# Attention: the far bias as one pass of four column groups per batch, the value round behind it

**Profiler page.** One profiled execution on the slowest core, in us unless ns is written; L12 is line 12 of the kernel. 1 busy time (PEld: TensorE's weight loads), 2 busy tenths in 40 slices (PEclk: granted clock), 3 DMA queues, 4 the chain that ended last, 5 costly groups with the idle time before them and its releaser, 6 DMA issues. The chain is left out here.

```text
span 2528.0 us, 42212 instructions
## 1 busy us (share of the span) xinstructions
PE 2368.9 (94%) x14291; PEld 1517.5 (60%) x14291; DVE 1926.6 (76%) x4358; ACT 1425.1 (56%) x2608; POOL 1045.5 (41%) x1030
## 2 busy tenths in 40 slices
PE   8999999999999999899999997999999999997992
PEld 4433333333333333577777775888888776886771
DVE  3888888888888881556666657999999989895356
ACT  3466666666666666435555536666566766644320
POOL 3412211211122111100001004999999877996354
PEclk9999999999999999999999998999999999998996
DMA  8644333333443301200000001111111221225694
GB/s 252 180 79 85 73 60 61 61 61 71 75 89 66 61 32 69 62 11 19 24 26 17 9 18 43 63 59 54 63 56 54 94 101 55 72 74 169 213 284 152
DMA packets 117325, 200.20 MB, mean 79 GB/s; under 512 B 16644, under 2 KB 75064, under 8 KB 113912
## 3 DMA queue, kind: packets, MB, share of 16 engines
q1 hardware_dynamic: 89880, 160.28, 24.6%
q10 hardware_dynamic: 21088, 20.45, 2.4%
q0 software_dynamic: 6144, 16.79, 2.1%
HBM read 114.18 MB, written 78.79 MB: 76 GB/s over the span
## 5 line engine op out<-in xcount | busy, mean ns | idle before, releaser
L628 ACT ACTIVATE ssm_in_dt<-att_s 128x512 f32<-128x512 f32 (+3 forms) x1280 | 598.4, 536 | 288.7 <-PE att_s L535 156.7
L535 PE MATMUL att_s<-att_qs,att_ks 49*128 49x512 f32 (+3 forms) x1280 | 457.8, 426 | 25.6 <-ACT ssm_in_dt L628 20.7
L522 PE MATMUL att_s<-att_ks,att_qs 49*128 49x512 f32 (+3 forms) x1280 | 448.0, 427 | 9.1 <-DVE att_qs L707 5.1
L535 PEld LDWEIGHTS att_s<-att_qs,att_ks 49*128 49x128 f32 x1280 | 210.4, 184 | 380.4 <-ACT ssm_in_dt L628 313.0
L1941 PE MATMUL ssm_ps<-ssm_hi,ssm_halves 128*128 128x512 f32 x1024 | 407.2, 398 | 14.4 <-DVE ssm_lo L2399 7.1
L1942 PE MATMUL ssm_ps<-ssm_lo,ssm_halves 128*128 128x512 f32 x1024 | 401.5, 392 | 0.0
L1943 PE MATMUL ssm_ps<-ssm_hi,ssm_halves 128*128 128x512 f32 x1024 | 401.3, 392 | 0.0
L2332 POOL TENSOR_TENSOR ssm_cc<-ssm_cc,ssm_h 128x512 f32<-128x512 f32 x256 | 332.5, 1299 | 75.8 <-DVE ssm_h L2428 67.2
L2341 POOL TENSOR_TENSOR ssm_out_z<-ssm_out_z,ssm_cc 128x512 f32<-128x512 f32 x256 | 339.0, 1324 | 0.1
L446 POOL TENSOR_SCALAR_AFFINE_SELECT ssm_in_dt<-ssm_in_dt 128x256 f32<-128x256 f32 x256 | 104.1, 407 | 568.1 <-ACT ssm_in_dt L628 549.9
L571 PE MATMUL att_o_ps<-ssm_in_dt,att_vst 128*32 128x512 f32 (+3 forms) x2560 | 301.5, 543 | 0.7 <-ACT ssm_in_dt L628 0.7
(11 more groups left out here) (331 smaller groups left out, 3692.9 us busy)
## 6 DMA issues: line engine op xcount, KB each, us to landing
qk_halves<-ssm_in_dt SPq DMA_DIRECT2D x64, 256.0 KB, 3.0
scan_halves<-ssm_halves SPq DMA_DIRECT2D x32, 512.0 KB, 2.9
ssm_halves<-scan_halves SPq DMA_DIRECT2D x32, 512.0 KB, 3.5
moe_sorted<-att_hidden SPq DMA_DIRECT2D x31, 512.0 KB, 10.0
moe_answers<-ssm_cc ACTq DMA_DIRECT2D x62, 256.0 KB
att_far<-bias_tables SPq DMA_DIRECT2D x96, 136.0 KB, 8.8
att_stage_q<-qk_halves SPq DMA_DIRECT2D x96, 128.0 KB, 4.5
att_stage_k<-qk_halves SPq DMA_DIRECT2D x96, 128.0 KB, 6.1
```

The costliest lines, as they stand in the source:

```text
L522: mm = nc.tensor.matmul(s1[:, S1_BANK[at], 0:hi - lo], qs[p % 3][half(b, ROWS), I * P:(I + 1) * P], ks[p % 3][half(b, ROWS), lo:hi], start ...
L535: mm = nc.tensor.matmul(s2[:, turn % RING, 0:hi - lo], ks[p % 3][half(b, ROWS), J * P:(J + 1) * P], qs[p % 3][half(b, ROWS), lo:hi], start ...
L628: nc.scalar.activation(prob[:, b, step % 2, x * CH + lo:(x + 1) * CH], s2[:, turn % RING, 0:CH - lo], ACT.Exp, scale=1.0 / HD).then_inc(s2 ...
```

**Timings so far.**

| | us |
|---|---|
| time, median of 3 runs (2535.66 to 2543.29) | 2539.67 |
| the profiled execution: its own time | 2529.75 |
| its span | 2528.0 |
| in the stretch from 160 to 840 us: TensorE busy | 658.2 of 680 |
| VectorE busy there | 571.1 |
| ScalarE busy there | 459.3 |
| far bias L551, matmuls busy, same stretch | 99.0 |
| value rounds L571, matmuls busy, same stretch | 227.6 |
| scores waiting for an exponential (L535's weight loads behind L628), same stretch | 235.1 |

**Reference program.**

```python
# B 2, S 2048, D 256, H 16 heads of 16
q, k, v = (z.reshape(b, s, H, hd).transpose(0, 2, 1, 3) for z in (q, k, v))
attn = jnp.einsum('bhqd,bhkd->bhqk', q, k) / jnp.sqrt(jnp.float32(d))
attn = jnp.where(causal[None, None], -jnp.inf, attn)
rel_idx = jnp.arange(s)[None, :] - jnp.arange(s)[:, None] + (s - 1)
bias = rpb[rel_idx].transpose(2, 0, 1)      # rpb has 1023 rows: far distances share one value
attn = attn + bias[None]
w = jax.nn.softmax(attn, axis=-1)
o = jnp.einsum('bhqk,bhkd->bhqd', w, v)
```

**Modification.** The three parts of the bias table lie one below another on 3 x 32 partitions and are contracted in one launch; a launch writes 32 rows of the score, so four launches in four column groups cover the 128 rows of one batch. Before, they lay side by side, and a launch contracted 64 rows into 64 rows for one part. In a step that isn't by batch, the two value rounds move from between the two batches of pieces 1 and 3 to behind `add_far` of pieces 0 and 2. The transpose of the row maxima and the copies of the sums change places in the order of step 0.

```diff
-WIN = 8 * P + P // 2
+QUARTER, PARTS = P // 4, 3
+WIN = FAR * P + P - QUARTER
...
-                if (step, x) == (0, 2) and 0 <= p < PAIRS:
+                if (step, x) == (0, 3) and 0 <= p < PAIRS:
                     turns["row", p, 0] = at
...
-        far = [sp.sb(f"far{s}", [P, 3, WIN], BF16) for s in range(2)]
+        far = [sp.sb(f"far{s}", [PARTS * QUARTER, WIN], BF16) for s in range(2)]
...
-        flip_b = sp.sb("flip_b", [P, 2, P], BF16)
+        flip_b = sp.sb("flip_b", [PARTS * QUARTER, QUARTER], BF16)
...
-                for r in range(2):
-                    for part in range(3):
-                        eng.dma_start(far[h % 2][half(r), part], window(1 + part, h)).then_inc(far_loaded[h % 2], 16)
+                for part in range(PARTS):
+                    eng.dma_start(far[h % 2][quarter(part), :], window(1 + part, h)).then_inc(far_loaded[h % 2], 16)
...
-                for part in range(3 if far_lo < hi else 0):
-                    for b in range(2):
-                        for s in range(2):
-                            at = far_lo - (J + FAR) * P + s * P // 2
-                            rows = half(1 - s)
-                            mm = nc.tensor.matmul(s2[rows, (turn + b) % RING, far_lo - lo:hi - lo], flip_b[half(b), s, rows],
-                                                  far[p % 2][half(b), part, at:at + hi - far_lo], start=False, stop=part == 2)
-                        if part == 2:
-                            mm.then_inc(s2_ready, 1)
+                for b in range(2 if far_lo < hi else 0):
+                    for g in range(4):
+                        at = far_lo - (J + FAR) * P + P - (g + 1) * QUARTER
+                        mm = nc.tensor.matmul(s2[quarter(g), (turn + b) % RING, far_lo - lo:hi - lo], flip_b[:], far[p % 2][:, at:at + hi - far_lo],
+                                              start=False, stop=True)
+                    mm.then_inc(s2_ready, 1)
...
-                            if b == 0 and x in (1, 3) and p >= 0:
-                                if step > 0 and p < PAIRS:
-                                    sums(p, step - 1, x // 2)
-                                if step == 0 and p > 0:
-                                    sums(p - 1, STEPS - 1, x // 2)
+                            if b == 0 and x in (1, 3) and (step > 0 and 0 <= p < PAIRS and ROUNDS[step] == SQUARE):
+                                sums(p, step - 1, x // 2)
...
                             add_far(p, step, x)
-                        if (step, x) == (0, 2) and 0 <= p < PAIRS:
+                        if x in (0, 2) and step > 0 and 0 <= p < PAIRS and ROUNDS[step] != SQUARE:
+                            sums(p, step - 1, x // 2)
+                        if x in (0, 2) and step == 0 and p > 0:
+                            sums(p - 1, STEPS - 1, x // 2)
+                        if (step, x) == (0, 3) and 0 <= p < PAIRS:
                             turn_max(p, 0)
...
-                        if (step, x) == (0, 3) and p > 0:
+                        if (step, x) == (0, 2) and p > 0:
                             copy_out(p - 1)
```

More of the change, by code:

```diff
@@ L246, in phase_attention @@
         ident = sp.sb("ident", [P, P])
-        flip = sp.sb("flip", [P, 2, P])
-        flip_b = sp.sb("flip_b", [P, 2, P], BF16)
+        flip = sp.sb("flip", [PARTS * QUARTER, QUARTER])
+        flip_b = sp.sb("flip_b", [PARTS * QUARTER, QUARTER], BF16)
         hidden = sp.sb("hidden", [P, CH])
@@ L283, in window, with quarter @@
             at = t.tables[part, ds(h, 1), 0:1]
-            return bass.AP(tensor=at.tensor, offset=at.offset, ap=[[1, P // 2], [1, WIN]])
+            return bass.AP(tensor=at.tensor, offset=at.offset, ap=[[1, QUARTER], [1, WIN]])
+        def quarter(n):
+            return slice(n * QUARTER, (n + 1) * QUARTER)
         def half(b, rows=P // 2):
@@ L366, in _ @@
             eng.wait_ge(ones_set, 2)
-            for r in range(2):
-                for s in range(2):
-                    eng.dma_start(flip[half(r), s], t.squares[half(s), 1]).then_inc(const_loaded, 16)
+            for part in range(PARTS):
+                eng.dma_start(flip[quarter(part), :], t.squares[P - QUARTER:P, 1, 0:QUARTER]).then_inc(const_loaded, 16)
             eng.dma_start(hidden[:, CH - P:CH], t.squares[:, 2]).then_inc(const_loaded, 16)
@@ L511, in _ @@
                 project(use)
-            eng.wait_ge(const_loaded, 96)
+            eng.wait_ge(const_loaded, 80)
             eng.wait_ge(const_cast, 2)
@@ L595, in _ @@
                         eng.wait_ge(mrow_loaded[1 - step // 2], 32 * (p + 1))
-                        eng.wait_ge(far_loaded[p % 2], 96 * (p // 2 + 1))
+                        eng.wait_ge(far_loaded[p % 2], 48 * (p // 2 + 1))
                     for x in range(SLOTS):
```

**Outcome.** The edit cost 1.9% of the run time.

The changed kernel takes 2585.64 us (median of 10 runs, 2564.28 to 2614.04) beside 2534.88 us before (10 runs, 2529.49 to 2543.29): ratio 1.0192, 95% interval 1.0152 to 1.0232. The ratio is that of the means, with the slowest run of the changed kernel (2614.04 us) left out as one in a slower state; by the medians it is 1.020. The change is slower beyond the noise; whether by more or less than 2% the interval leaves open. The spread of the changed kernel is 50 us, where the kernel before has 14.

The account below looks back on a forecast made before the run. TensorE's matmuls were taken to set the pace in attention. Savings less added waits left 0.2 us per head, some 0.4 allowing for narrower pieces, 6 to 8 us in all: 2532 us, range 2506 to 2551.

Parts of the forecast that it names:

- the sum: Attention, per head: savings from far block and earlier value round less added pair waits, leaving 0.2 us, some 0.4 with allowance.
- The saving of the far block: Far bias in attention: three passes become two, 0.43 us per 512-wide block, 1.9 us per head, 31 us in all.
- The value round directly behind it: After the far block: round starts after about 0.43 us instead of 1.19, saving 8.5 us per head.
- Four pairs of scores behind the value round instead of three: After the value round: fourth pair waits for the first's exponential, 1.70 us instead of 0.89, at eight places per head.
- The sum of the order: Moved value rounds, per head: 8.5 us saved by the earlier start, 8.3 us lost to the pairs moved behind.
- its rival: First-piece value rounds wait for last exponential and GpSimd's cut: 0.1 us at 192 rounds, about 2553 us; slower given 0.22.
- A fifth pair in front of a by-batch step: Four places per head running into a by-batch step: a fifth pair costs about 0.45 us more.
- The forecast's two tails: Attention waits: slower side, value-round waits add up to about 2553 us; faster side, waits hide and 31 us or more arrive.

**Why the prediction was wrong.**

The forecast was 2532 us, 2506 to 2551, the likeliest single outcome being faster; measured was 2585.64 us, 1.9% slower.

**The main cause is TensorE's granted clock, which no term of the sum held.** The sum took each duration at the clock of the kernel before, 1.00 all through attention up to the last head. In the changed kernel it fell to 0.50 seven times between 160 and 960 us, 123 us together, and those seven heads took 41 us more than seven of its heads at full clock, of the 59 us between the spans of the two kernels; at full clock its heads were 12 us longer in all. That this comes from less work in the array per time, and not from the launches' form, was shown by putting work back: with four launches that add zeros in each far block, 21 us of extra work, the falls shrank from 123 to 7 us and the kernel took 2576.14 us, no more than without them. Each half of the change brings falls. With the new far bias alone (heads of 54.37 us at full clock) there were 58 us below full clock; with the new order alone 17 us; with both, the fewer launches in the longer head, 123 us. What exactly the clock answers to, launches, columns or something that goes with them, is not shown. The times of single runs say the same: the changed kernel's runs go from 2564.28 us at a mean clock of 0.966 to 2614.04 us at 0.939, 18 us per 0.01. Carried on to 0.977, the middle clock of 13 runs of the kernel before, that is an estimate of 2544 us, inside the range forecast (2506 to 2551) and slightly slower than before. The Trainium skill describes the pattern in "TensorE: Matmul & The Clock Gate", section "A second HAM failure mode: psum-queue depth-cycling": a kernel that cycles through its PSUM banks idles briefly between groups so often that the clock swings between its two levels. The trace agrees in part: the clock is at 1.00 and 0.50 by turns, and a head has 3.5 us of idle time in pieces of some tenths of a microsecond. But with the new far bias alone a head had 1.9 us of idle time, about as before (1.8), and the clock fell all the same, and with the zeros it had 3.1 us and the clock hardly fell, so short idle times alone don't explain it here.

**The saving of the far block: right.** Taking the far bias from three passes per block to two was put at 1.9 us per head. With the new far bias alone a head at full clock fell from 56.03 to 54.37 us, 1.66.

**The value round directly behind it: right where nothing else holds it.** It was to start about 0.43 us after a 512-wide block instead of 1.19; it starts after 0.44. One detail adds to it: with the old 64 x 64 launches in the new order it starts 0.77 us (365.10 less 364.33 in that trace) after a block of three passes, 0.64 us of columns, so some 0.13 us are lost where 64 x 64 launches are followed by 128 x 32 ones. Between the new 96 x 32 and the value launches of 128 x 32 next to nothing is lost: the round starts 0.44 us after a block whose two passes take 0.43. The Trainium skill ("TensorEngine Tiling (Array Packing)", section "Key Properties") says that changing the tiling mode drains TensorE; the 0.13 us agree with that, though no run shows the drain by itself.

**Four pairs of scores behind the value round instead of three: right.** They were put at 1.70 us instead of 0.89, the fourth waiting for the exponential of the first; 1.74 to 1.75 us were measured behind wide blocks.

**The sum of the order: mis-sized.** The saving of 8.5 us per head by the earlier value round already held the far block's 1.9 us, so moving the rounds by itself was to cost 1.7 us per head (8.3 less 6.6). With the new far bias in both, the order took a head from 54.37 to 56.86 us: 2.5. Most of the missing 0.8 us goes back to a wait that the prediction named as its rival, at 0.1 us for each of 12 rounds per head (1.2 us), and left out of the sum: a value round in the first piece behind a by-batch step waits for GpSimd to cut the last square of that step. It starts 0.91, 0.75 and 0.70 us after its far block where 0.44, 0.44 and 0.23 would do without a wait, 1.25 us per head at three places, and 0.1 us at the fourth. In the old order the pair between the two hid it. So the rival's total per head was nearly right, though it comes from three places and not from twelve. A fifth pair in front of a by-batch step cost 0.6 us (2.19 against 1.58 in the old order) where 0.45 was taken. Against these two, three of the eight places with a fourth pair cost only 0.47 to 0.57 us instead of 0.81. In step 0, where the copies of the sums now come right behind the round on both engines, the next-head scores wait behind VectorE (0.46 and 0.32 us in the trace), and the head loses 0.9 us against the old order. This account is read from the traces; no run took one of these waits away. So at full clock the change would have been worse by 0.8 us per head, not better by 0.4.

**The forecast's two tails** were both about waits: that they add up, at 2553 us (its own terms, 0.2 us saved per head and 192 waits of 0.1 us, give 2556, which lies outside the range stated), or that they hide. Neither asked what the engine's clock would do when it has less to do.

**What to carry to other kernels.**

Where TensorE is the busy engine at full clock, taking launches away and adding short waits can both cost time through the granted clock: read PEclk and the heads (or tiles) one by one, and compare the ones at full clock with one another before judging a change. Test the two halves of a change apart: here the far bias alone was 0.4% faster, the order alone 2.6% slower. Work that is moved next to its producer loses what stood between them as cover; count for each moved block which results it needs and when each of them is done.

**What the runs showed of the hardware that was not expected.**

TensorE's matmuls filled 94 to 97% of the stretch from 160 to 960 us in every kernel, and its clock still fell to half for 3 to 44 us at a time. That share doesn't tell whether it falls: with the new far bias alone it was 774.26 of 800 us, as before (774.61), with 58 us of falls where the kernel before had none; with the pass of zeros it was 757.48, with 7 us of falls, and in the changed kernel 759.15, with 123. A fall of 7 us cost 2.3 us, one of 27 or 34 us cost 9.2 or 11.4: about a third of a microsecond per microsecond at half clock. That it isn't half may be because part of a head's time is waiting that a slower array doesn't lengthen; no run shows it. In every kernel the clock also fell in the last head, which has no next head's scores to do (before: 991 to 998 us), and it differed from run to run of the same program, which spread the times by up to 50 us. Why the falls of the changed kernel begin 35 or 43 us into a head, though work added elsewhere in the head prevents them too, is left open.
